# Layer 1 of a graph network: half-step state transfers, small operands in PSUM, counting ahead of the output wait

## What was changed

Layer 1's GpSimd program is reordered into half steps: scatter a pair of states, gather four node rows, gather the same pair for the next group; the node rows now come three groups ahead in the program. In VectorE's program `look_back`, `rows_of_maxima` and the copy of edge numbers go ahead of the wait for the edge network's output. In layers 1 and 2 small or shared operands move from SBUF to PSUM: the norm's `total` and `rstd`, layer 1's `lower`, `ones`, `share`, `bias0`, `sumb`, layer 2's `own_key` and `best`.

```diff
@@ Norm
-        self.total, self.ssq, self.root, self.rstd = (sb(k, [P, n]) for k in ("total", "ssq", "root", "rstd"))
+        self.ssq, self.root = (sb(k, [P, n]) for k in ("ssq", "root"))
+        if small is None:
+            self.total, self.rstd = (sb(k, [P, n]) for k in ("total", "rstd"))
+        else:
+            self.total, self.rstd = small[:, 0:n], small[:, n:2 * n]
@@ second_layer
+        psP = ps("psP", [P, 2 * P + 4 * G + 2 * G * SLOTS + F])
+        lower, ones = psP[:, 0:P], psP[:, P:2 * P]
+        lo = 2 * P + 4 * G
+        share = psP[:, lo:lo + 2 * G * SLOTS].rearrange("p (a q) -> p a q", q=SLOTS)
+        bias0 = psP[:, lo + 2 * G * SLOTS:]
+        sumb = ps("sumb", [P, 2 * G, F])
@@ second_layer, GpSimd
-            def chain(g, ahead):
-                pool.wait_ge(at_ready, g + 1)
-                for n in range(2):
+            def next_states(g, n):
+                if live(g):
+                    pool.wait_ge(at_ready, g + 1)
                     wait(pool, state_out[2 * n], 16 * g)
                     wait(pool, state_out[2 * n + 1], 16 * g)
                     pool.nop(nofuse=True)
                     gather_state(g, (2 * n, 2 * n + 1))
-                    ahead(2 * n, 2 * n + 2)
+
+            gather_x(0, range(2 * G))
+            gather_x(1, range(2 * G))
+            pool.wait_ge(norm.centred, 1)
+            pool.nop(nofuse=True)
+            gather_x(2, range(2 * G))
+            for n in range(2):
+                next_states(0, n)
+            for g in range(NG):
+                if live(g + 3):
+                    pool.wait_ge(norm.centred, g + 2)
+                    pool.nop(nofuse=True)
                 for n in range(2):
                     pool.wait_ge(merged, 2 * g + n + 1)
                     pool.nop(nofuse=True)
                     scatter_state(g, (2 * n, 2 * n + 1))
-                    ahead(4 + 2 * n, 6 + 2 * n)
...
+                    if live(g + 3):
+                        gather_x(g + 3, range(G * n, G * n + G))
+                    next_states(g + 1, n)
@@ second_layer, VectorE: look_back and shares read lower, ones, bias0, share, sumb from PSUM
@@ second_layer, VectorE, body
                 if live(g):
-                    dve.wait_ge(out_ready, g + 1)
-                    nc.vector.tensor_tensor(biased[:, :, :], psV[:, :, :], along(M.b2row[:, :], G), ALU.add).then_inc(out_used, 1)
+                    look_back(g, u, i)
+                    rows_of_maxima(g)
+                    s.done(nc.vector.tensor_copy(M.V1[:, cols(g), F], M.eid1[:, cols(g)]))
                 if live(g + 1):
                     states(g + 1, 1 - u, (g + 1) // 2 if isinstance(g, int) else i + u)
                 if live(g):
-                    look_back(g, u, i)
+                    dve.wait_ge(out_ready, g + 1)
+                    nc.vector.tensor_tensor(biased[:, :, :], psV[:, :, :], along(M.b2row[:, :], G), ALU.add).then_inc(out_used, 1)
                     dve.wait_ge(out_used, g + 1)
                     s.done(nc.vector.tensor_scalar(M.V1[:, cols(g), 0:F], biased[:, :, :], 0.0, None, ALU.max))
-                    s.done(nc.vector.tensor_copy(M.V1[:, cols(g), F], M.eid1[:, cols(g)]))
-                    rows_of_maxima(g)
@@ third_layer
+        psP = ps("psP", [P, T + 4 * G + 2 * G * F])
+        own_key = psP[:, 0:T]
+        best = psP[:, T + 4 * G:].rearrange("p (a f) -> p a f", f=F)
-                equal_keys(nc, M.key["dst"], g, keys[:, u, :, :], same, cross).then_inc(keys_free, 1)
+                equal_keys(nc, own_key, g, keys[:, u, :, :], same, cross).then_inc(keys_free, 1)
```

More of the change, by code:

```diff
@@ L239, with __init__ @@
 class Norm:
-    def __init__(self, nc, M, sb, sem, n):
+    def __init__(self, nc, M, sb, sem, n, small=None):
         self.nc, self.M, self.n = nc, M, n
-        self.total, self.ssq, self.root, self.rstd = (sb(k, [P, n]) for k in ("total", "ssq", "root", "rstd"))
+        self.ssq, self.root = (sb(k, [P, n]) for k in ("ssq", "root"))
[3 more added lines that the diff above has]
+            self.total, self.rstd = small[:, 0:n], small[:, n:2 * n]
         self.diff, self.sq, self.normed, self.h = (sb(k, [P, n, F]) for k in ("diff", "sq", "normed", "h"))
@@ L826, in second_layer @@
         inv = sb("inv", [P, 2 * G])
-        share = sb("share", [P, 2 * G, SLOTS])
         num = sb("num", [P, 2 * G, SLOTS, F])
@@ L830, in second_layer @@
         sumn = sb("sumn", [P, 2 * G, F])
-        sumb = sb("sumb", [P, 2 * G, F])
         attr = [sb(f"attr{u}", [P, G, F]) for u in range(2)]
@@ L855, in second_layer @@
         keys_free = sem("keys_free")
-        norm = Norm(nc, M, sb, sem, 2 * G)
+        norm = Norm(nc, M, sb, sem, 2 * G, psP[:, 2 * P:2 * P + 4 * G])
         gaps_ready, fade_ready, at_ready = sem("gaps_ready"), sem("fade_ready"), sem("at_ready")
@@ L1035, in shares @@
                 s.sync()
-                s.done(nc.vector.tensor_tensor(sumb[:, :, :], sumn[:, :, :], along(M.bias0[:, :], 2 * G), ALU.add))
+                s.done(nc.vector.tensor_tensor(sumb[:, :, :], sumn[:, :, :], along(bias0, 2 * G), ALU.add))
                 s.sync()
@@ L1049, in look_back @@
                         s_last = nc.vector.scalar_tensor_tensor(
-                            hits[:, G * n + j, :], keys[k][:, u, j, :], M.key[k][:, at], M.lower[:, :],
+                            hits[:, G * n + j, :], keys[k][:, u, j, :], M.key[k][:, at], lower,
                             ALU.is_equal, ALU.mult, accum_out=M.rank[k][:, at])
@@ L1056, in look_back @@
                         last = nc.vector.scalar_tensor_tensor(
-                            seen[n][j - 1][:, :, :], keys[k][:, u, 0:j, :], M.key[k][:, at], along(M.ones[:, :], j),
+                            seen[n][j - 1][:, :, :], keys[k][:, u, 0:j, :], M.key[k][:, at], along(ones, j),
                             ALU.is_equal, ALU.mult, accum_out=M.before[k][:, at])
@@ L1122, in _ @@
                 s.done(nc.vector.memset(M.before[k][:, :], 0.0))
+            for to, value in ((lower, M.lower), (ones, M.ones), (bias0, M.bias0)):
+                s.done(nc.vector.tensor_copy(to, value[:, :]))
             s.sync()
@@ L1299, in third_layer @@
         top = sb("top", [P, 2 * G, W])
-        best = sb("best", [P, 2 * G, F])
         bases_in = sb("bases_in", [P, NB, F])
@@ L1335, in third_layer @@
         w2_in, w2_ready = sem("bases_in"), sem("bases_weights")
-        norm = Norm(nc, M, sb, sem, 2 * G)
+        norm = Norm(nc, M, sb, sem, 2 * G, psP[:, T:T + 4 * G])
         hT_psum, hT_ready = sem("hT_psum"), sem("hT_ready")
@@ L1510, in _ @@
             s.done(nc.vector.memset(WB2[:, :, :, :], 0.0))
+            s.done(nc.vector.tensor_copy(own_key, M.key["dst"][:, :]))
             nc.vector.memset(V[:, :, :], 1.0).then_inc(ones_ready, 1)
```

## The computation

```python
# layer 1
e_feat = concat([x[src], x[dst], edge_attr]);  v = relu(e_feat @ W1 + b1) @ W2 + b2
x_new = maximum(segment_max(v, dst), x)
# layer 2
msg = einsum('eb,ebo->eo', w_comp[etype], einsum('ei,bio->ebo', h[src], weight))
a = tanh(relu(sum((h[src] @ A1.T + b) * (h[dst] @ A2.T + b2 + rel_emb[etype])) / sqrt(32)))
h_new = relu(segment_sum(a * msg, dst) + h[src[last edge of the node]] @ self_loop)
# each layer: x = x + layer(relu(layernorm(x)))
```

## Baseline

| what | value |
|---|---|
| time, median of 3 runs (lowest to highest) | 4808.33 us (4808.12 to 4811.79) |
| the profiled execution's own time | 4810.31 us |
| its span in the profile | 4808.6 us |
| busy: POOL (GpSimd), DVE (VectorE), PE, ACT | 3562.4, 3224.4, 2316.8, 1213.0 us |
| layer 1's stretch, 1150 to 2201 us: POOL, DVE busy | 781.52, 594.13 of 1051 us |
| layer 2's stretch, 2212 to 3060 us: POOL, DVE busy | 672.06, 626.17 of 848 us |

### Its profile

How to read it: one execution, slowest core, us unless ns; L and a number is a source line. 1 busy time by engine, 2 the same in 40 slices (tenths; PEclk the granted TensorE clock), 3 DMA queues, 4 the chain that set the end, 5 groups by cost and what they waited for, 6 DMA issues and landing times. The chain is left out here.

```text
span 4808.6 us, 36294 instructions
## 1 busy us (share of the span) xinstructions
PE 2316.8 (48%) x8270; PEld 1594.0 (33%) x8270; DVE 3224.4 (67%) x9245; ACT 1213.0 (25%) x2584; POOL 3562.4 (74%) x3174
## 2 busy tenths in 40 slices
PE   4076666731221212223666666566666455545540
PEld 2043333321111111112444444355554344434430
DVE  7188888853555555656777777578888576676665
ACT  2033333311222222221222222222222132222222
POOL 7777777755777777776777777677777677777765
PEclk9578877765555555555666666666666565656565
DMA  7623232233333333332333333356666455555448
GB/s 278 230 65 88 83 91 80 88 125 87 97 96 95 97 98 95 102 89 54 66 66 60 64 66 65 75 131 144 145 144 143 84 128 106 109 117 124 105 98 332
DMA packets 396085, 530.51 MB, mean 110 GB/s; under 512 B 248682, under 2 KB 281499, under 8 KB 381147
## 3 DMA queue, kind: packets, MB, share of 16 engines
q0 software_dynamic: 166208, 97.04, 16.5%
q1 hardware_dynamic: 102458, 228.53, 14.6%
q10 hardware_dynamic: 127200, 202.61, 12.5%
HBM read 337.20 MB, written 190.72 MB: 110 GB/s over the span
## 5 line engine op out<-in xcount | busy, mean ns | idle before, releaser
L1270 POOL DMA_INDIRECT sums<-e_part,sum_at x392 | 623.3, 1590 | 154.8 <-issue 115.1
L1404 PE MATMUL e_psB<-e_WB,e_hT 128*128 128x512 f32 x392 | 321.9, 917 | 244.1 <-DVE e_prod L1468 244.1
L1248 PE MATMUL e_psV<-e_V,e_same 128*128 128x33 f32 x1176 | 297.6, 342 | 269.8 <-ACT e_part L1997 228.9
L288 PE MATMUL e_psT<-ident,H 128*128 128x128 f32 x98 | 33.7, 447 | 773.1 <-ACT H L281 773.1
L1248 PEld LDWEIGHTS e_psV<-e_V,e_same 128*128 128x128 f32 x1176 | 255.9, 266 | 330.5 <-issue 194.3
L1270 POOL DMA_INDIRECT square_sums<-e_part,square_at x196 | 311.0, 1587 | 72.9 <-issue 58.2
L1250 PE MATMUL e_psV<-e_V,e_cross 128*128 128x33 f32 x1764 | 364.6, 339 | 0.0
L288 PE MATMUL e_psT<-ident,e_h 128*128 128x128 f32 x294 | 95.0, 389 | 536.4 <-ACT e_h L281 199.3
L1250 PEld LDWEIGHTS e_psV<-e_V,e_cross 128*128 128x128 f32 x1764 | 330.6, 262 | 0.0
L605 PE MATMUL e_psX<-e_WB,e_hT 128*128 128x425 f32 x392 | 249.8, 728 | 144.5 <-DVE e_prod L745 121.3
L913 POOL DMA_INDIRECT maxes<-e_new,max_at x196 | 223.7, 1141 | 94.9 <-issue 66.4
(11 more groups left out here) (313 smaller groups left out, 8236.1 us busy)
## 6 DMA issues: line engine op xcount, KB each, us to landing
H<-softmax ACTq DMA_DIRECT2D x33, 1632.0 KB, 7.3
softmax<-H ACTq DMA_DIRECT2D x1, 53312.0 KB, 145.7
e_nA<-maxes ACTq DMA_DIRECT2D x33, 1584.0 KB, 8.9
maxes<-zeros SPq DMA_DIRECT2D x49, 1056.0 KB, 6.0
sums<-zeros SPq DMA_DIRECT2D x49, 528.0 KB, 5.2
e_keys<-keyT_src SPq DMA_DIRECT2D x98, 256.0 KB, 3.6
e_keys<-keyT_dst SPq DMA_DIRECT2D x98, 256.0 KB, 3.5
d_S<-square_sums SPq DMA_DIRECT2D x17, 792.0 KB, 8.9
```

The lines of the kernel that those rows point to most:

```text
L288: last = self.nc.tensor.transpose(psT[:, n, :], rows.rearrange("p a f -> p (a f)"), self.M.ident[:, :])
L1248: last = nc.tensor.matmul(psV[:, j, :], same[:, j, :], V[:, j, 0:width], start=True, stop=j == G - 1)
L1270: nc.gpsimd.indirect_dma_start(out=sums, out_offset=rows_at(at, G * g + j), in_=part[g % 2][:, j, :], in_offset=None, compute_op=ALU.add). ...
L1404: nc.tensor.matmul(psB[j % 2][:, :, :].rearrange("p f b -> p (f b)"), hT[:, 0, :], WB2[:, j, :, :].rearrange("p f b -> p (f b)"), start=Tr ...
```

## A guess before measuring

The prediction took layer 1 to be bound by GpSimd's queue. From 4808 us it subtracted 42 for layer 1 and 10 for layer 2, giving about 4757 us, range 4728 to 4795 us.

## Measured

The edit saved 1.7% of the run time.

| what | before | after |
|---|---|---|
| time, median of 4 runs each (lowest to highest) | 4808.23 us (4806.55 to 4811.79) | 4725.98 us (4717.59 to 4729.60) |
| layer 1 on GpSimd's queue, first node gather to end of last scatter | 1091.8 us | 1015.4 us |
| of it the 784 indirect transfers | 804.5 us | 762.9 us |
| of it the gaps between them | 287.3 us | 252.5 us |
| layer 2, first to last start of a source gather | 839.8 us | 831.5 us |

The ratio is 0.9826, with a 95% interval of 0.9815 to 0.9838: 82 us less. The layer 1 lines of the table are sums over the rows of each trace's timeline. Layer 1 gives 76.4 us, 41.6 in the transfers themselves and 34.8 in the gaps; layer 2 gives 8.3; layer 1 begins 3.6 us later than before.

The account below looks back on a forecast made before the run.

Parts of the forecast that it names:

- Layer 1 is bound by GpSimd's queue.: Layer 1: sixteen transfers fill GpSimd's queue for about 21.6 us a group, while VectorE idles 7.09 us of it.
- The 68 us to be gained: Layer 1: 1.4 us a group over 49 groups, from transfers that last longer and a few short waits.
- the prediction's own undisturbed durations: Layer 1, per group: twelve gathers at 0.952 us, four scatters at 0.992, sixteen gaps of 0.30, making 20.2 us.
- The moved operands take 42 of 68 us in layer 1.: Layer 1: PSUM operands stop VectorE's two SBUF reads holding off GpSimd, except in the halving sum and its successor; some 42 us.
- The half-step order removes small waits only; the counting moves work that has slack.: Layer 1: sixteen transfers remain, each scatter gets five microseconds to land; counting moves VectorE work with slack; no term in the sum.
- The way to the other side: the second scatter waits for a late second merge.: Layer 1: VectorE's later second merge makes the queue wait some 2 us a group, about 4880 us; chance of slower 0.06.
- Layer 2: 10 us.: Layer 2: source gathers lose 82 ns each against their minimum, 16 us in all; keys in PSUM recover 10.

## Looking back

### Why the prediction missed the size

**The main cause of the result.** Layer 1 was held by a loop through GpSimd and VectorE, not by GpSimd's queue. State gather, first merge, 11.68 us of VectorE (counting, softmax shares, norm), second merge, its scatter, four transfers, next state gather: 3.76 + 11.68 + 1.00 + 5.16 is the whole 21.60 us of a group, and in 48 of 49 groups the second scatter starts 1.0 us behind the start of the second merge. The new order of the queue, together with the counting in front of the waits, opens the loop, and then the queue itself binds, with 20.39 us in the group followed in the trace and 20.86 in the median while the operands are still in SBUF. Order and counting alone, with every operand in SBUF, took 4764.0 us, 48.5 less than before. The proof is a single line of VectorE's program, with the queue's order untouched: in the old order with the operands in PSUM, moving the second merge ahead of the softmax shares brought the time from 4803.9 to 4748.3 us (the kernel before stood at 4812.6 and 4808.6 beside them), and in layer 1 the gaps between the transfers shrank by 39.5 us and the transfers by 8.4. With SBUF operands the same line brought 4767.2 us, 41 less than before; there 18.5 us of layer 1's gain are gaps, and 26.4 are transfers that VectorE, at its shifted times, stretches less.

The loop is not all of it. Of layer 1's 76.4 us, 18.3 lie ahead of the third group's first scatter: the first state gather starts 32.1 us behind the layer's first node gather, where it was 43.0 before (37.3 with the new order and the counting late). The new program fills the pipeline faster.

- *"Layer 1 is bound by GpSimd's queue."* This step failed. The trace had the sixteen transfers running nearly end to end in 21.60 us, and VectorE idle for 7.09 us; both are true and neither says what binds. The queue waited for the second merge, 0.52 us in the median against its usual 0.30, in 48 of 49 groups, and that sign was passed over. VectorE's idle time was its wait inside the loop. The 68 us to be gained were too few as well: against the prediction's own undisturbed durations, layer 1's transfers had 50 us to lose and its gaps 52, because 49 groups of 21.6 us leave out the layer's start and end (1058 us against 1091.8).
- *The moved operands take 42 of 68 us in layer 1.* The transfers did shrink by 41.6 us, but the size was right by luck: the operands alone took 35.4 us out of them and the new order alone 16.8. The mechanism was right, but in the old order it pays almost nothing: with the operands in PSUM alone the gaps grew by 31.1 us as the transfers lost 35.4, and the kernel took 4803.9 us, 8.7 less than before, while by the traces layer 2 alone gave 7.7. Only where the queue binds does it count: with one operand, `share`, put back into SBUF in the changed kernel, it took 4745.7 us, 19.8 more, and layer 1's transfers 18.3 more.
- *The half-step order removes small waits only; the counting moves work that has slack.* This term was put at nothing, and it is the larger one. Order and counting gave 48.5 us. The counting is needed for it: the changed kernel with the counting behind the waits took 4792.4 us, 66 more, because the landing of node rows, the counting, the shares and the second merge then close a new loop of 21.30 us. What the counting alone gives in the old order was not run.
- *The way to the other side: the second scatter waits for a late second merge.* It did not happen in the changed kernel, where the merge is done 2.5 us early. But it is just what happened with the operands alone and with the counting late, where the queue stood idle for 1.08 and 1.13 us in front of that scatter against its usual 0.30. The 4880 us put on it do not come out of its terms: 2 us in 49 groups on 4808, less layer 2's 10, are 4896.
- *Layer 2: 10 us.* It gave 8.3, and 7.5 to 8.6 in the other three pairs of kernels that differ in these operands.

The forecast of 4757 us (its sum gives 4756) was 31 us too high: 34.8 us of gaps that were put at nothing, less 0.4 in the transfers, 1.7 in layer 2 and 3.6 by which layer 1 begins later; the other 2 us are not accounted for. The changed kernel is also 22 us ahead of the old order with PSUM operands and the early merge. By the traces layer 1 has 24.3 us of difference: 11.5 ahead of the third group's first scatter, 9.7 in the 43 groups behind it, 3.1 at the end.

The Trainium skill, page "SBUF — State Buffer", section "Who interferes with whom", says that a VectorE instruction with two SBUF inputs contends with a GpSimd instruction that reads SBUF, and that one with at most one SBUF input does not, outside its two-port modes. The traces agree with both: a gather that starts inside the multiplication of two SBUF operands lasted 1.47 us, and one beside the same multiplication with `share` in PSUM 0.97 us.

### What to carry to other kernels

A queue that is nearly full can still be a passenger: add up the closed loop from a buffer's gather through the other engine and back, and if it equals the period, shorter transfers only become waits. Look for the engine's small regular wait (0.52 us against 0.30 here) and move what the loop does not need, such as the softmax shares, behind the result that the loop waits for; only then are shorter transfers worth their length.

### What the hardware showed

A stretched transfer lasts longer by nearly what is left of the VectorE instruction that it starts in, less some 0.1 us: in the kernel before, a scatter began 0.84 us before the end of the multiplication and lasted 0.71 us longer than its median, in 42 of 49 groups; in the old order with the operands in PSUM, a gather began 0.51 us before the end of the halving sum (two SBUF inputs) and lasted 0.42 us longer, in the median of the 30 groups where they met. The two-input instruction that came next, while the same transfer was still running, added nothing. VectorE paid nothing for reading the small operand from PSUM: the multiplication took 1225 ns before and 1220 after, one counting instruction of 128 columns 346 and 340 ns.
